# One more wait in GpSimd's program: the low half of a unit's inputs after VectorE's row bias of a later unit

## What was changed

In GpSimd's iterations 3 to 42, `x_low(u + 3)` starts only once VectorE has done `row_bias(u + 5)` (`s_cb` counts the row biases done). What is computed, the order on each engine and everything else stay as they were.

```diff
-            def iteration(u, agg_, exp_, fin_, split):
+            def iteration(u, agg_, exp_, dots_, fin_, split):
                 skip_scale(u)
                 rstd(1, u - 1)
                 new_x_scale(u - 1)
...
                 if agg_:
                     rstd(0, u + 2)
+                if dots_:
+                    pool.wait_ge(s_cb, u + 6)
                 if exp_:
                     x_low(u + 3)
 
             for u in range(3, U):
-                iteration(u, u + 2 < U, u + 3 < U, layer(u - 1) == L - 1, w2_beside(u))
+                iteration(u, u + 2 < U, u + 3 < U, u + 5 < U, layer(u - 1) == L - 1, w2_beside(u))
```

## The program it belongs to

```python
mask = adjacency_matrix.astype(jnp.float32) + jnp.eye(n, dtype=jnp.float32) > 0
for l in range(attn_w.shape[0]):
    si = x @ attn_w[l, :d]
    sj = x @ attn_w[l, d:]
    scores = si[:, :, None] + sj[:, None, :] + attn_b[l]
    scores = jnp.where(scores >= 0, scores, 0.2 * scores)
    scores = jnp.where(mask, scores, -jnp.inf)
    attn = jax.nn.softmax(scores, axis=-1)
    agg = jnp.einsum('bij,bjd->bid', attn, x)
    h = layernorm(x + agg, g1[l], beta1[l])
    ff = jax.nn.gelu(h @ W1[l] + b1[l], approximate=False) @ W2[l] + b2[l]
    x = layernorm(h + ff, g2[l], beta2[l])
# and at the end: layernorm(input + x)
```

## Baseline

| what | value |
|---|---|
| median time of three executions | 1277.55 us (1276.8 to 1280.62) |
| profiled execution | 1281.0 us, span 1279.3 us |
| PE busy | 1186.1 us (93%) |
| DVE busy | 1135.4 us (89%) |
| ACT busy | 1022.6 us (80%) |
| POOL busy | 843.1 us (66%) |

### Profiler output for the unedited kernel

One profiled execution on the slowest core, in us unless ns is written; L12 is line 12 of the kernel. 1 busy time (PEld: TensorE's weight loads), 2 busy tenths in 40 slices (PEclk: granted clock), 3 DMA queues, 4 the chain that ended last, 5 costly groups with the idle time before them and its releaser, 6 DMA issues. The chain is left out here.

```text
span 1279.3 us, 24844 instructions
## 1 busy us (share of the span) xinstructions
PE 1186.1 (93%) x8353; PEld 831.4 (65%) x8353; DVE 1135.4 (89%) x3326; ACT 1022.6 (80%) x1846; POOL 843.1 (66%) x628
## 2 busy tenths in 40 slices
PE   3798899999999999999999999999999999999995
PEld 3665566666666666666666666666677777766763
DVE  6799999999999999989998999899988888887755
ACT  3587688878887887888788878887899999999763
POOL 1455577756765665566556656665688888888875
PEclk9799899999999999999999999999999999999998
DMA  8764335334422222332222222422334444534422
GB/s 260 180 178 103 92 91 124 79 80 97 85 43 58 59 51 49 51 59 50 50 50 59 50 50 58 60 42 58 75 67 107 109 83 110 106 84 108 99 67 66
DMA packets 248747, 107.15 MB, mean 84 GB/s; under 512 B 204936, under 2 KB 240812, under 8 KB 248620
## 3 DMA queue, kind: packets, MB, share of 16 engines
q1 hardware_dynamic: 248620, 105.57, 37.1%
HBM read 42.62 MB, written 12.58 MB: 43 GB/s over the span
## 5 line engine op out<-in xcount | busy, mean ns | idle before, releaser
L467 PE MATMUL f_bank<-w_hi,g_hi 128*128 128x256 bf16 x1532 | 419.0, 273 | 2.6 <-DVE g_lo L936 2.1
L467 PE MATMUL f_bank<-w_lo,g_hi 128*128 128x256 bf16 x1532 | 418.9, 273 | 0.0
L467 PE MATMUL f_bank<-w_hi,g_lo 128*128 128x256 bf16 x1532 | 418.8, 273 | 0.0
L651 ACT ACTIVATE f_bank<-f_bank,cols 128x512 f32<-128x512 f32 x384 | 252.6, 658 | 151.7 <-PE f_bank L455 151.1
L455 PE MATMUL f_bank<-nt_hi,w_hi 128*128 128x512 f16 x768 | 292.5, 381 | 48.2 <-DVE g_lo L936 47.7
L936 DVE TENSOR_TENSOR g_lo<-f_bank,g_hi 128x512 bf16<-128x512 f32 x384 | 260.4, 679 | 74.3 <-ACT g_hi L659 74.0
L455 PE MATMUL f_bank<-nt_lo,w_hi 128*128 128x512 f16 x768 | 292.2, 381 | 0.0
L455 PE MATMUL f_bank<-nt_hi,w_lo 128*128 128x512 f16 x768 | 292.2, 381 | 0.0
L659 ACT ACTIVATE g_hi<-f_bank 128x512 bf16<-128x512 f32 x384 | 227.1, 592 | 54.9 <-PE f_bank L467 52.1
L834 DVE SCALAR_TENSOR_TENSOR junk<-x_store,attn_row 128x256 f32<-128x256 f32 x384 | 239.2, 678 | 0.0
L1222 POOL TENSOR_TENSOR x_store<-x_store,g_row 128x1024 f32<-128x1024 f32 x47 | 151.9, 3233 | 131.0 <-DVE x_store L947 131.0
(11 more groups left out here) (85 smaller groups left out, 2093.2 us busy)
## 6 DMA issues: line engine op xcount, KB each, us to landing
stage<-in_adj SPq DMA_DIRECT2D x16, 512.0 KB, 5.0
x_store<-in_x SPq DMA_DIRECT2D x16, 512.0 KB, 4.4
mask<-mask_store SPq DMA_DIRECT2D x32, 256.0 KB, 2.9
stage<-in_x SPq DMA_DIRECT2D x16, 512.0 KB, 4.1
out<-stage SPq DMA_DIRECT2D x15, 512.0 KB, 3.2
x_store<-in_L_gnn_W SPq DMA_DIRECT2D x6, 1024.0 KB, 6.9
mask_store<-mask SPq DMA_DIRECT2D x16, 256.0 KB, 3.0
pt_hi<-p_hi SPq DMA_TRANSPOSE x48, 3.1
```

Of the source, the lines that this page charges most:

```text
L467: mm = pe.matmul(f2_bank[:, t, :], a[q % 3][:, t * P:(t + 1) * P], b[:, l, c, :], start=(c == 0 and i == 0 and t % 2 == 0), stop=(c == FC ...
L651: act.activation(f1_bank[q % NB1][:], f1_bank[q % NB1][:], ACT.Gelu, bias=b1_col[:, l, c:c + 1])\
```

## Expected

The prediction took TensorE as the bound, made to wait once by VectorE in most iterations; 30 iterations x 1.44 us = 43 us off 1277.5 gave 1234.5. It predicted 1235 us, 8 in 10 between 1228 and 1248.

## On the chip

Change in run time: -3.4%.

| | before | after |
|---|---|---|
| median time | 1278.13 us (1276.8 to 1280.62) | 1235.41 us (1233.21 to 1237.78) |
| profiled execution | 1281.0 us, span 1279.3 us | 1233.21 us, span 1231.5 us |
| PE busy | 1186.1 us (93%) | 1176.6 us (96%) |
| DVE busy | 1135.4 us (89%) | 1019.9 us (83%) |
| POOL busy | 843.1 us (66%) | 829.9 us (67%) |

The time after is 0.9664 of the time before (95% interval 0.9639 to 0.9689), 42.7 us less. The profiled execution before is slower than all four timed ones and that after is the fastest of its four, so their spans differ by 47.8 us; the medians are the better measure. VectorE does the same instructions and is busy for 115.5 us less.

A forecast was written before the change was run, and what follows sets the result against it.

The forecast's parts named there:

- one gap of 1.23 us in an iteration: In most iterations TensorE starts hidden chunk 3 1.23 us late, waiting for VectorE's low half of chunk 0.
- the long attention dots: Two VectorE dots take 2.34 and 2.56 us against 0.42, seemingly held while GpSimd works on the same memory.
- VectorE's next operations: Behind the row bias VectorE turns to PSUM operations and statistics, which showed no stretch beside GpSimd elsewhere.
- VectorE's chain: VectorE's path to the low half of chunk 0 shortens by some 4 us, more than TensorE's 1.23 us wait.
- 30 iterations times 1.44 us: Iterations 3 to 32 have the 25.30 us period; each falls to the third layer's 23.86 us.
- the 43 of the sum: Forecast total gain: 30 x 1.44 = 43 us, from 1277.5 to 1234.5 us.
- 9 us between the new end of the low half and its first reader: The delayed low half is first read in the next iteration's aggregation, some 9 us after its new end.
- The danger that it named: If VectorE isn't relieved, the moved pair delays the reciprocal deviation and VectorE 0.6 us in 40 iterations: 1302 us; slower 0.04.

## Looking back

### Why the prediction was right

The main cause, shown by the runs: before, GpSimd's low half of the inputs and skip scale ran beside VectorE instructions that they hold up, for about 4 us in every iteration of the first 30 or so, and TensorE waited at hidden chunk 3 for what VectorE then made late. The added wait moves the pair behind these instructions. The kernel went from 1278.13 to 1235.41 us (ratio 0.9664, 0.9639 to 0.9689). With the same wait set only one dot, the low half of the probabilities and the row bias earlier (1.6 us) the kernel took 1278.05 us, as long as before; with the pair's work cut to a sliver and no wait at all it took 1223.85 us.

- What bounds the kernel. The prediction read TensorE as the bound, with one gap of 1.23 us in an iteration that ended when VectorE's low half of hidden chunk 0 came. It holds: TensorE's waits for that low half fell from 47.7 us to 7.8, and from 200 to 1100 us its busy time is 100 of 100 us in each stretch.

- Where VectorE lost its time. The prediction said that the long attention dots were held by GpSimd and did no more work than the short ones. It holds: in the kernel after, all dots behind the first 100 us take 0.42 us, and VectorE is busy for 115.5 us less with the same instructions. With two multiplications on unrelated scratch memory at the pair's old place, two dots took 2.11 and 2.10 us again and the kernel 1257.38 us, so the hold does not come from data that the two engines share. The Trainium skill, page "SBUF — State Buffer", section "SBUF: two separate sides", says that VectorE and GpSimd share one pair of SBUF ports, that a VectorE instruction in a two-port mode, or with two SBUF inputs beside a GpSimd instruction that reads SBUF, needs it too, and that whoever starts first keeps it for the whole instruction while the other is fully blocked. The trace agrees: each held dot of the iteration read before ended within 0.3 us of the GpSimd instruction that it overlapped.

- Where the pair would do no harm. The prediction counted on VectorE's next operations, which read PSUM, and on the statistics not being held. It holds: beside the moved pair the low half of the hidden values took 0.69 us and the sum with the skip rows 1.22, their usual times. The condition of two SBUF inputs in the Trainium skill, page "SBUF — State Buffer", section "SBUF: two separate sides", fits: each of these two has one of its inputs in PSUM. The statistics began only after the moved pair had ended (653.82 against 653.53). With unrelated work in the pair's old place the pair came later still, and four of them took 1.39 us beside the skip scale, as long as in the kernel before while GpSimd was idle.

- Why 4 us of hold cost 1.4. The prediction said only that VectorE's chain would shorten by more than TensorE waits. The runs give the size of the slack in the second layer: a hold of 1.9 us (only the skip scale moved, 1239.6 us) leaves TensorE full, one of 3.4 us (unrelated work in the pair's old place, 1257.38 us) costs 0.7 us of each iteration and one of 4.1 us (the kernel before) costs 1.4. By these about 2.7 us are free, an estimate. It can be read from the trace after, too: the low half of chunk 0 starts at 649.38 after 0.38 us of idle time, ends at 650.07 and is wanted at 652.32, so 0.38 + 2.25 = 2.6 us.

- The size. The prediction took 30 iterations times 1.44 us, from a period of 25.30 us and one of 23.86 us in the third layer, where the final norm's work already puts the pair later. The period after is 23.91 us, so 1.39 us for each, and 42.7 us were measured in all against the 43 of the sum. Taking the goal from a stretch of the same kernel that already ran in the new order gave the right size for each iteration. That the totals agree to 0.3 us is in part luck: of the 47.8 us between the two profiled executions, 41.1 lie in 29 intervals between the starts of VectorE's sum with the skip rows (one for each unit), 1.42 us each, and the rest, which the sum did not have, in the first iterations (5.6 us) and ahead of the first sum (1.3 us, 92.4 against 91.1). These two executions lie further apart than the medians.

- What was off. The prediction put 9 us between the new end of the low half and its first reader; it is 7.6 us (651.20 to 658.83, the start of the aggregation), still far from a wait. The danger that it named, the reciprocal deviation held back by the later pair, stayed away: GpSimd is idle for 2.29 us before it.

What made the first iterations shorter stays open in part: between 100 and 200 us TensorE's waits for the low half of the hidden values fell from 11.8 to 7.8 us, and how much of the rest is the spread between executions no run shows.

### What to carry to other kernels

An instruction whose duration varies several times over with the same shape may be held inside, as the dots were here: look for what runs on the other engine just then, since this time counts as busy and shows in no wait. Put GpSimd's large work beside VectorE operations that read PSUM; a semaphore that delays the less urgent engine can be a gain, but its place counts, as 1.6 us earlier nothing of the gain was left. A side engine needs to be relieved only down to its slack: here taking away 2.1 us of the 4 already brought nearly all of the gain (1239.6 us against 1235.41).

### What the runs showed of the hardware that was not expected

- Even a VectorE instruction of 4 elements for each partition is held until the GpSimd instruction beside it ends: with the wait on the third dot the row bias (128x4) took 2.32 us instead of 0.22 and ended at 660.03, the skip scale at 660.01.
- The hold goes both ways and alternates. With the wait on the third dot, where the low half of the probabilities got in between, GpSimd's skip scale took 3.34 us instead of 2.37. Beside held instructions GpSimd itself is little slower: its low half of the inputs took 2.31 us before and 2.13 after.
- GpSimd's multiplication of a 128x1024 float tile by itself took about 2.05 us, less than the 2.37 us of the skip scale on as many elements (one of whose inputs is a row repeated over the tiles); no run shows why.
